# Two orders changed where a fused block passes from attention to its feed-forward part: the loads of weight units 6 and 7, and the rounding of the last tile's inputs

## The diff under test

SyncE issues the loads of units 6 and 7 before it waits for the last attention product and for the staged tiles' stores. ScalarE makes the high parts of tile 15 in group 2, right behind that group's first snapshot, and no longer at the end of its group 1.

```diff
@@ block.sync
                 if 8 <= t < 8 + EARLY:
                     load_unit(t - 8)
+            for u in range(EARLY, EARLY + 2):
+                load_unit(u)
             sp.wait_ge(attn_done, NT)
             for j in range(2):
                 sp.wait_ge(stage_stored, 16 * (j + 1))
                 sp.dma_start(bc1[j].rearrange("p m s e -> p (m s e)"), bc_d[j]).then_inc(bc1_loaded, 16)
-            for u in range(EARLY, EARLY + 2):
-                load_unit(u)
             sp.wait_ge(lo_ready, NT)
@@ block.scalar
                     take(snap1, run_bank[k]).then_inc(snap1_ready, 1)
                     if g == 0:
                         hi_part(LAST - 2)
+                    if g == 2:
+                        hi_part(LAST)
                 if g:
                     hi_of(g - 1, 0)
@@
                     for u in turned_in[g]:
                         if u not in dn_index:
                             cast_unit(u)
-                if g == 1:
-                    hi_part(LAST)
```

## The computation

```python
mod = (silu(c) @ wmod).reshape(1, 6, 1, 1024)          # sa, ca, ga, sb, cb, gb; ga and gb clamped to |g| >= 0.25
h = layernorm(x) * (1 + ca) + sa                        # x is 2048 x 1024, float32
x = x + ga * (h @ (W * blockmask).T + bias)             # W is 1024 x 1024
h = layernorm(x) * (1 + cb) + sb
g = h @ (gate_w * gate_s).T                             # 2752 x 1024, int32 in -128..127
u = h @ (up_w * up_s).T
x = x + gb * ((silu(g) * u) @ (down_w * down_s).T)      # 1024 x 2752
```

## Where the time went without the edit

| what | value |
|---|---|
| median time | 1208.21 us |
| profiled execution, time | 1208.16 us |
| its span | 1206.3 us |
| PE busy | 1109.4 us (92%) |
| mean granted clock of PE | 0.975 |
| all named PE waits between 330 and 800 us | 9.0 us: 5.5 for VectorE's L1296, 3.5 for ScalarE's L823 |
| longest SyncE wait ahead of the reloads (L468) | 38.5 us, for the last attention product |

### Its profile

One profiled execution on the slowest core, in us unless ns is written; L12 is line 12 of the kernel. 1 busy time (PEld: TensorE's weight loads), 2 busy tenths in 40 slices (PEclk: granted clock), 3 DMA queues, 4 the chain that ended last, 5 costly groups with the idle time before them and its releaser, 6 DMA issues.

```text
span 1206.3 us, 12834 instructions
## 1 busy us (share of the span) xinstructions
PE 1109.4 (92%) x4656; PEld 520.8 (43%) x4656; DVE 680.2 (56%) x845; ACT 405.7 (34%) x731; POOL 372.6 (31%) x364
## 2 busy tenths in 40 slices
PE   0386896999998899999999999999999999999998
PEld 0332453545543344444444444444444444444443
DVE  6978966887667486666666666655442222222222
ACT  2202334445544444454545454543331000000000
POOL 4414626555663434334433443332110000000000
PEclk9996978999998999999999999999999999999999
DMA  9998114434425344555555555521446434334320
GB/s 333 198 328 239 36 35 140 140 87 122 149 96 183 87 94 119 141 149 142 145 142 151 139 146 143 135 80 44 186 132 228 149 114 146 120 135 146 108 99 35
DMA packets 95919, 167.08 MB, mean 139 GB/s; under 512 B 18736, under 2 KB 61232, under 8 KB 93168
## 3 DMA queue, kind: packets, MB, share of 16 engines
q1 hardware_dynamic: 78544, 125.34, 35.4%
q0 software_dynamic: 11504, 40.38, 11.4%
q10 hardware_dynamic: 5808, 0.55, 0.4%
HBM read 117.47 MB, written 48.76 MB: 138 GB/s over the span
## 4 chain that ended last, share of the span: by engine, by line
PE 75%; DVE 12%; DMA 4%; issue 3%; POOL 3%; SPq 2%; ACT 1%; DVEq 1%; POOLq 0%; ACTq 0%
PE pA L995 28%; PE pB L995 13%; PE pB L1071 12%; PE pA L1071 12%; PE pA L921 7%; DVE work L1167 4%; DMA work<-in_L_attn_weight 2%; DMA work<-in_L_ffn_gate_w 1%; PE pB L912 1%; DVE work L1118 1%; SPq L427 1%; DVE work L1165 1%; DVE small L1089 1%; SPq L420 1%; DMA work<-in_L_wmod 1%
## 5 line engine op out<-in xcount | busy, mean ns | idle before, releaser
L995 PE MATMUL pA<-work 128*128 128x512 f16 x1680 | 380.5, 381 | 9.1 <-DVE work L1296 5.5
L995 PEld LDWEIGHTS pA<-work 128*128 128x128 f16 x1680 | 164.9, 98 | 210.2 <-DVE work L1296 6.3
L921 PE MATMUL pA<-work 128*128 128x512 f32 x512 | 233.5, 614 | 20.6 <-ACT work L719 11.4
L995 PE MATMUL pB<-work 128*128 128x512 f16 x752 | 177.2, 381 | 0.0
L921 PEld LDWEIGHTS pA<-work 128*128 128x128 f32 x512 | 99.4, 198 | 139.9 <-issue 117.0
L657 POOL DMA_DIRECT2D h_scratch<-work x84 | 64.5, 768 | 289.4 <-DVE work L1310 283.2
L1071 PE MATMUL pA<-work 128*128 128x512 f16 x672 | 147.7, 379 | 0.0
L1071 PE MATMUL pB<-work 128*128 128x512 f16 x672 | 147.7, 379 | 0.0
L823 ACT ACTIVATE work<-pA 128x512 f32<-128x512 f32 x126 | 75.2, 597 | 209.9 <-PE pA L995 209.6
L1310 DVE SCALAR_TENSOR_TENSOR work<-work 128x512 f16<-128x512 f16 x84 | 69.0, 821 | 115.6 <-ACT work L829 115.6
L719 ACT ACTIVATE work<-pB,small 128x128 f32<-128x128 f32 x256 | 92.5, 482 | 121.4 <-issue 43.0
(11 more groups left out here) (112 smaller groups left out, 951.6 us busy)
## 6 DMA issues: line engine op xcount, KB each, us to landing
work<-in_L_wmod SPq DMA_DIRECT2D x12, 2048.0 KB, 14.7
work<-h_scratch SPq DMA_DIRECT2D x16, 1376.0 KB, 6.1
h_scratch<-work POOLq DMA_DIRECT2D x84, 256.0 KB, 3.1
work<-in_L_ffn_gate_w SPq DMA_DIRECT2D x84, 128.0 KB, 3.6
work<-in_L_ffn_up_w SPq DMA_DIRECT2D x84, 128.0 KB, 3.6
work<-in_L_ffn_down_w SPq DMA_DIRECT2D x96, 112.0 KB, 2.5
work<-in_L_attn_data SPq DMA_DIRECT2D x16, 512.0 KB, 4.3
x_scratch<-work POOLq DMA_DIRECT2D x16, 512.0 KB, 5.8
```

Source lines behind the costliest of these rows:

```text
L921: last = pe.matmul(pA[:, 2 * par(t) + h, :], hT1[par(t)][:, c, :], wT[:, c, h * H:(h + 1) * H], start=(c == 0), stop=(c == KT - 1))
L995: last = pe.matmul(ps, w[:, m, c], bc[b][:, mv_, s, c], start=begin, stop=(i == n - 1 and c == KT // 2 - 1 and s == 1), skip_group_check=True)
```

## Forecast, written ahead of the run

TensorE was taken to bound the kernel where the change acts. 2.7 us from the transfer, about 0.3 from the reordering and 0.2 from the clock made 3.2 us off 1208.2: 1205.0 us, range 1203.0 to 1206.7.

## Timing with the edit

Change in run time: -0.47%.

The kernel after took 1201.91 us (median of five, 1201.69 to 1203.72) beside 1208.44 us for the kernel before (five, 1207.43 to 1208.61): ratio 0.9953, 95% interval 0.9942 to 0.9964. Timed again in a later session the same kernel took 1202.73 us beside 1208.11 us, 5.4 us less, ratio 0.9951 (0.9933 to 0.9969).

What follows compares the result with a forecast made beforehand.

Steps and rivals of the forecast that it cites:

- The transfer: First stop, behind the attention stage: unit 6 requested ahead of the reloads removes VectorE's 2.68 us wait; 2.9 us stays.
- The second stop's length: Second stop: TensorE runs two more products, then stands some 2.3 to 3.2 us for the second snapshot.
- The clock: Slow products behind the first stop: a shorter stop may give back up to 1 us; 0.2 us in the sum.
- The reordering by itself: Second stop, tile 15's high parts behind the first snapshot: worth -0.1 to 0.8 us, about 0.3 in the sum.
- The way to a slower kernel: Two close stops keep TensorE slow through the third group: five more products at 3.60 us, 1214 us; chance slower 0.04.

## Afterwards

### Why the time fell by 6.5 us and not by 3.2

The cause of the outcome: between the end of the attention stage and the third group of the next stage TensorE sets the pace, and it stood still twice there. The change took 3.4 us of standing out of these stops (5.54 + 3.13 = 8.67 us before, 2.79 + 2.49 = 5.28 us after), and with that 2.9 us of running at half clock behind them (4.34 us lost before, 1.40 after). Together that is 6.33 us of the 6.4 us by which the span shrank; the time ahead of the stops and the time behind them were the same in both profiles to within 0.1 us. Over the runs timed the kernel after was 6.5 us faster, and 5.4 us when both were timed again. Three profiled executions of the kernel after took 30.2, 30.9 and 30.1 us for the stretch; the one profile of the kernel before took 36.5.

**The transfer: right.** The prediction said that unit 6, requested ahead of the two reloads, would be there before VectorE was free, and that 2.7 us of the first stop would go while 2.9 us stayed. The stop went from 5.54 to 2.79 us. With the loads moved alone it was 2.76 us, so this part is the loads' own; that kernel took 1205.45 us beside 1207.81 (ratio 0.9960 to 0.9985).

**The second stop's length: right, near the short end, on a path reckoned too long.** It said that the high parts, now behind the first snapshot, would make TensorE stand two products later for 2.3 to 3.2 us. It stood 2.49 us, 0.64 less than before. From the end of the high parts to the end of the second snapshot it had reckoned about 4.3 us (from its 399.3 that leads to 403.6, where it wrote 403.4); measured were 3.3 us, 397.93 to 401.23. With 4.3 us the stop would have been 3.5 us long. Most of the missing 1.0 us is VectorE's low part, 0.82 us instead of the 1.57 us before: the first snapshot no longer stood ahead of the exchange with VectorE (hi, low, sum, SiLU, second snapshot), and so the low part began 0.36 us ahead of GpSimd's last sum instead of 0.13 us behind it. The prediction did not have this, so that the length fell inside its bounds is in part luck.

**The clock: this step failed.** The prediction put the clock into the sum with 0.2 us, out of "up to 1 us" behind the first stop, and wrote that the second stop would come "with its slow products", as before. Measured were 1.25 us behind the first stop and 1.69 behind the second, 2.9 in place of 0.2. Of the 3.1 us by which the stretch beat the forecast, 2.7 are this term, 0.3 the second stop's length and 0.05 the transfer. I took a half-clock stretch for a fixed companion of any stop. Seven profiled executions of five kernels (the two compared, each half of the change alone, and the kernel after with a longer second stop) show something else: of nine stops between 2.46 and 2.79 us, five were followed by half clock (1.4 to 1.7 us lost) and four by full clock; all of five stops between 3.12 and 5.54 us were followed by half clock, 1.70 us lost behind those up to 4 us and 2.4 to 2.6 behind those over 5. So bringing both stops to 2.5 to 2.8 us turned a loss of 4.3 us, which came behind every longer stop profiled, into one that comes at some stops only; in each of the three executions of the kernel after it came at exactly one of the two. That the second stop of the profiled execution was spared was luck of that execution: with its 1.7 us lost as well, it would have been about 4.7 us faster, still more than forecast, but inside the stated range.

The Trainium skill, "TensorE: Matmul & The Clock Gate", Part 1, states that the gate has two levels, 1.2 and 2.4 GHz, and that its observation runs free of the kernel, so that the point of change differs between executions. The traces agree: a granted clock of 1.00, or of 0.50 to 0.51, in stretches cut where it changes, and in one and the same program the 16 matmuls behind the second stop in 3.63 us or in 5.17 us.

**The reordering by itself.** The prediction held it to be worth 0.3 us. With the high parts moved alone, the first stop as long as before, the kernel took 1206.39 us beside 1207.81 us, ratio 0.9974 to 1.0008, which settles nothing; in its profile the second stop was 2.46 us and the clock fell behind it. Four profiled executions have the high parts moved and no work added, one of that kernel and three of the kernel after. In all four the second stop was 0.4 to 0.7 us shorter than before. The 1.7 us of clock depend on the execution: of these four, two lost 1.55 and 1.70 us behind the second stop and two lost 0.02 us or less. The two halves of the change, each alone, took 2.4 and 1.4 us off the median, 3.8 us together, and both at once took 5.4 to 6.5 us; single runs with one half alone spread over 6 and 8 us, too far to tell this from chance. The runs don't fix the reordering's worth closer.

**The way to a slower kernel**, in the prediction, was that two stops close together keep TensorE at its low rate through the third group. It didn't happen: between the stops of the kernel after the granted clock was 1.00 for 18.6 us.

What stays open: what decides at a stop of 2.5 to 2.8 us. It isn't the first stop's length (the clock held at the second stop behind a first stop of 2.79 us, and fell there behind one of 2.77 us), and it isn't the length within this band (it fell at 2.46 us and held at 2.78). A reading that fits the sentence above on the gate's observation is that it is when in time the stop comes; no run here moved that alone, so it is not shown.

### What to carry to other kernels

When a stop of the engine that sets the pace is shortened, count the wait and then the work behind it: here each of the five stops of 3.1 us or more brought 1.7 us of half clock or more, and getting it under 2.8 us was worth up to that on top of the wait. Take such a loss as a chance, not as a constant. Before an effect of 1 to 2 us is credited to a reordering, look at several executions, and compare the stretch in which it acts and not the whole time: here the time ahead of that stretch alone differed by 1.4 us between executions of one kernel. And request what the next stage needs first ahead of bulk transfers that it needs later: 0.5 MB behind two reloads of 1.8 MB each landed 13.85 us after its last request, and cost TensorE 2.7 us; requested ahead of them, each of its four parts landed in 2.8 us (median).

### What the runs showed of the hardware that I had not expected

The half-clock stretch doesn't need a long stop: it followed stops of 2.46, 2.74, 2.76 and (twice) 2.79 us, and did not follow stops of 2.48, 2.49, 2.77 and 2.78 us.

Which of two colliding instructions pays depended on who was first, in all seven profiled executions. VectorE's low part (128x512 float16, two operands in SBUF) took 0.82 us in the four executions where it began before GpSimd's sum L614, which then took 1.48 to 1.49 us in place of 1.15. In the other three GpSimd began 0.05 to 0.14 us ahead and kept its 1.15 us, and VectorE took 1.57 to 1.65. Where GpSimd had no sum beside it, the same VectorE instruction took 0.69 us. The kernel before:

```profile
402.95 1.15 POOL L614 TENSOR_TENSOR work<-work 128x512 f16<-128x512 f16 x1
...
403.08 1.57 DVE L1310 SCALAR_TENSOR_TENSOR work<-work 128x512 f16<-128x512 f16 x1 [6.14 <-ACT work L829]
```

The Trainium skill, "GPSIMD Engine Reference", section 1, Specifications, states that GpSimd shares its SBUF interfaces with VectorE and contends with VectorE instructions that have two SBUF inputs. These rows agree.
